# A gated AdaLN block: weights' scan and denominators ahead of v, and a quotient by VectorE's reciprocal in quarters

### What does this kernel compute?

```python
h = _layernorm(x) * (1 + ca) + sa
# mixing part
qkv = _rms(h) @ w_qkv.T
q, k, v = jnp.split(qkv, 3, axis=-1)
q, k = _rms(q), _rms(k)
w = jnp.exp(k)
kv_cum = jnp.cumsum(w * v, axis=1)
w_cum = jnp.cumsum(w, axis=1)
y = jax.nn.sigmoid(q) * (kv_cum / (w_cum + 1e-06))
u, g = jnp.split(y @ w_swiglu.T, 2, axis=-1)
x = x + ga * (h + u * jax.nn.silu(g) @ w_out.T)
# feed-forward part
h = _layernorm(x) * (1 + cb) + sb
x = x + gb * ((jax.nn.silu(h @ w_gate.T) * (h @ w_up.T)) @ w_down.T)
```

### Which lines change?

The scan of the weights (`sum_weights`) is taken out of `weigh` and put, with the denominators, ahead of v's arrival; its result goes to a buffer of its own (`k_sum`) for chunks 1 to 3, and the denominator to `q_fm` instead of a PSUM bank. For these chunks the guess, GpSimd's product and the Newton step go; VectorE takes the reciprocal of the denominator in four pieces of 128x256, one in each of four tiles, and one product (`divide_y`) gives y. Chunk 0 keeps the guess. With it the diff moves other work: chunk 2's statistics and normalisation from the end of block 0 to its begin and middle, its squares and scaling in block 1 from tiles 1 and 3 to tiles 0 and 1, `take_out` and low halves to other places in the order, the feed-forward gate vector from VectorE to GpSimd, and GpSimd's folding and splitting of the feed-forward weights behind two new waits (`hs_ok` 4 and `x2_ok` 1). The sums of squares are issued on TensorE ahead of the scan block's first tile, in blocks 2 and 4.

```diff
--- before.py
+++ after.py
@@ -70,7 +70,7 @@
     return b in SCAN_IN and j in EARLY[b == 0]
 
 
-EARLY = {True: (0, 2, 3, 4, 5), False: (0, 4)}
+EARLY = {True: (0, 2), False: (0,)}
 PARTS = "kqv"
 
 
...
@@ -257,8 +258,14 @@
         def v_bank(c, f):
             return out_ps[1 - f] if c == 0 else tr_ps[f]
 
-        def den_bank(c, f):
+        def y_bank(c, f):
             return gate_ps[f] if c == 0 else tr_ps[f]
+
+        def den_of(c, f):
+            return gate_ps[f][:, :] if c == 0 else q_fm[:, f, :]
+
+        def k_sum_of(c, f):
+            return (k_fm if c == 0 else k_sum)[:, f, :]
 
         block = ctx.enter_context(nc.Block())
 
@@ -496,23 +503,24 @@
             for t in range(NB * J):
                 b, j = divmod(t, J)
                 hidden_tile(t)
-                if b in SCAN_IN and j == (2 if b == 0 else 0):
+                if b == 0 and j == 2:
                     sums(SCAN_IN[b])
+                if b in PROJECT_IN and j == 4:
+                    transit_h(PROJECT_IN[b])
+                if b in PROJECT_IN and j == 5 and BLOCKS[b - 1][0] == MIX:
+                    transit_x(BLOCKS[b - 1][1])
                 if t >= LAG:
                     down_tile(t - LAG)
+                if j == J - 1 and b + 1 in SCAN_IN:
+                    sums(SCAN_IN[b + 1])
                 if b in SCAN_IN:
                     if j == (3 if b == 0 else 1):
                         project_v(SCAN_IN[b])
                 elif j == 0 and b - 1 in SCAN_IN and b > 1:
                     transit_x(BLOCKS[b - 2][1])
                 elif b in PROJECT_IN:
-                    c = PROJECT_IN[b]
-                    if j == 4:
-                        transit_h(c)
-                    if j == 5 and BLOCKS[b - 1][0] == MIX:
-                        transit_x(BLOCKS[b - 1][1])
                     if j in (5, 6):
-                        project("kq"[j - 5], c)
+                        project("kq"[j - 5], PROJECT_IN[b])
                 else:
                     if j == 6 and BLOCKS[b - 1][0] == MIX:
                         transit_x(BLOCKS[b - 1][1])
...
@@ -593,21 +606,21 @@
 
                 for f in range(KD):
                     act.wait_ge(den_ok, KD * c + f + 1)
-                    nc.scalar.activation(k_fm[:, f, :], den_bank(c, f)[:, :], ACT.Ln).then_inc(ln_ok, 1)
+                    nc.scalar.activation(k_sum_of(c, f), den_of(c, f), ACT.Ln).then_inc(ln_ok, 1)
                     act.wait_ge(ln_ok, KD * c + f + 1)
-                    nc.scalar.activation(k_fm[:, f, :], k_fm[:, f, :], ACT.Exp, scale=-1.0).then_inc(guess_ok, 1)
+                    nc.scalar.activation(k_sum_of(c, f), k_sum_of(c, f), ACT.Exp, scale=-1.0).then_inc(guess_ok, 1)
 
             def y_high(c):
                 if c >= 2:
                     act.wait_ge(up_full, J * (BLOCKS.index((MIX, c - 2)) + 1))
                 for f in range(KD):
                     act.wait_ge(y_ok, KD * c + f + 1)
-                    nc.scalar.activation(y_hi[c % 2][:, f, :], den_bank(c, f)[:, :], ACT.Copy).then_inc(y_hi_ok, 1)
+                    nc.scalar.activation(y_hi[c % 2][:, f, :], y_bank(c, f)[:, :], ACT.Copy).then_inc(y_hi_ok, 1)
 
             def h_squares(c, tokens=range(TT)):
 
                 if c >= 2:
-                    act.wait_ge(sum_full, KD * c)
+                    act.wait_ge(y_ok, KD * c)
                 if c == 1:
                     for f in range(KD):
                         act.wait_ge(tr_full[f], turn("h", 0) + 1)
...
@@ -721,7 +734,7 @@
 
             for t in range(NB * J + 1):
                 b, j = divmod(t, J)
-                if t >= 1 and not split_early(t - 1):
+                if t >= 1 and t != 2 and not split_early(t - 1):
                     hi_tile(t - 1)
                 if t < NB * J:
                     silu_tile(t)
@@ -731,31 +744,27 @@
                     if j == 0:
                         take_squares("q", 1)
                         hi_tile(0)
-                    if j in (3, 4):
-                        hi_tile(t)
                     if j == 1:
                         for n in range(5, J):
                             split_down_hi(MIX, n)
                     if j == 3:
                         act.wait_ge(ffn_in, 48)
-                    if j in (3, 4, 7):
-                        split_up_hi(FFN, (3, 4, 7).index(j))
+                    if j in (3, 4, 5):
+                        split_up_hi(FFN, j - 3)
                 if b in SCAN_IN:
                     c = SCAN_IN[b]
                     if j == (2 if b == 0 else 0):
                         nc.scalar.preload_act_table_set(LN_EXP)
-                        rms_factor(c, 0)
-                        rms_factor(c, 1)
+                        if b == 0:
+                            hi_tile(1)
+                        rms_factors(c)
                         hi_tile(t)
                         exp_k(c)
                         exp_q(c)
+                        if b == 0:
+                            token_rstd(2)
                         nc.scalar.preload_act_table_set(SILU)
-                    if j == (5 if b == 0 else 4):
-                        hi_tile(t)
-                        nc.scalar.preload_act_table_set(LN_EXP)
-                        recip_guess(c)
-                        nc.scalar.preload_act_table_set(SILU)
-                    if j == (6 if b == 0 else 5):
+                    if j == (7 if b == 0 else 5):
                         y_high(c)
                 if j == 1 and b - 1 in SCAN_IN and b >= 2:
                     take_x(BLOCKS[b - 2][1])
@@ -767,7 +776,7 @@
                             split_down_hi(FFN, n)
                 if b in PROJECT_IN:
                     c = PROJECT_IN[b]
-                    if j == (1 if b == 1 else 2):
+                    if j == (0 if b == 1 else 2):
                         h_squares(c)
                     if j == 4:
                         take_h(c)
@@ -873,13 +882,19 @@
                 dve.wait_ge(v_full, n)
                 nc.vector.scalar_tensor_tensor(out=v_fm[:, f, :], in0=v_bank(c, f)[:, :], scalar=-1.0, in1=k_fm[:, f, :],
                                                op0=ALU.mult, op1=ALU.mult).then_inc(v_used, 1)
-                dve.wait_ge(v_used, n)
-                link(nc.vector.tensor_tensor_scan(k_fm[:, f, :], one_col[:, :].to_broadcast([P, CH]), k_fm[:, f, :],
+                if c == 0:
+                    dve.wait_ge(v_used, n)
+
+            def sum_weights(c, f):
+
+                dve.wait_ge(w_ok, KD * c + f + 1)
+                link(nc.vector.tensor_tensor_scan(k_sum_of(c, f), one_col[:, :].to_broadcast([P, CH]), k_fm[:, f, :],
                                                   carry[:, 0, f:f + 1], ALU.mult, ALU.add))
-                later(nc.vector.tensor_copy(carry[:, 0, f:f + 1], k_fm[:, f, CH - 1:CH]))
+                later(nc.vector.tensor_copy(carry[:, 0, f:f + 1], k_sum_of(c, f)[:, CH - 1:CH]))
 
             def numerator(c, f):
 
+                dve.wait_ge(v_used, KD * c + f + 1)
                 link(nc.vector.tensor_tensor_scan(v_fm[:, f, :], one_col[:, :].to_broadcast([P, CH]), v_fm[:, f, :],
                                                   carry[:, 1, f:f + 1], ALU.mult, ALU.add))
                 nc.vector.tensor_copy(carry[:, 1, f:f + 1], v_fm[:, f, CH - 1:CH]).then_inc(num_ok, 1)
@@ -892,22 +907,40 @@
                 if c == 0 and f == 1:
                     dve.wait_ge(gate_raw_ok, 1)
                 settle()
-                nc.vector.scalar_tensor_tensor(out=den_bank(c, f)[:, :], in0=q_fm[:, f, :], scalar=1.0, in1=k_fm[:, f, :],
+                nc.vector.scalar_tensor_tensor(out=den_of(c, f), in0=q_fm[:, f, :], scalar=1.0, in1=k_sum_of(c, f),
                                                op0=ALU.add, op1=ALU.mult).then_inc(den_ok, 1)
 
-            def newton(c, f):
-
-                bank = den_bank(c, f)[:, :]
+            def den_by_guess(c, f):
+
                 dve.wait_ge(guess_ok, KD * c + f + 1)
-                link(nc.vector.tensor_tensor(bank, bank, k_fm[:, f, :], ALU.mult))
+                dve.wait_ge(v_used, KD * c + f + 1)
+                later(nc.vector.tensor_tensor(y_bank(c, f)[:, :], den_of(c, f), k_sum_of(c, f), ALU.mult))
+
+            def reciprocal_of_den(c, f, half):
+
+                dve.wait_ge(den_ok, KD * c + f + 1)
+                part = q_fm[:, f, half * (CH // 2):(half + 1) * (CH // 2)]
+                later(nc.vector.reciprocal(part, part))
+
+            def divide_y(c, f):
+
+                settle()
+                dve.wait_ge(num_ok, KD * c + f + 1)
+                nc.vector.scalar_tensor_tensor(out=y_bank(c, f)[:, :], in0=v_fm[:, f, :], scalar=-1.0, in1=q_fm[:, f, :],
+                                               op0=ALU.mult, op1=ALU.mult).then_inc(y_ok, 1)
+
+            def finish_y(c, f):
+
+                settle()
                 dve.wait_ge(ng_ok, KD * c + f + 1)
+                bank = y_bank(c, f)[:, :]
```

(113 more changed lines are left out.)

### Where does the old version spend its time?

The page is one execution under the profiler, slowest core; times in us unless marked ns, Lnnn a source line. Parts: engine busy times, 40 slices in busy tenths (PEclk is TensorE's granted clock), DMA queues, the critical chain, the costliest instruction groups (busy, mean ns, idle before and its releaser), DMA issues.

```text
span 365.9 us, 4871 instructions
## 1 busy us (share of the span) xinstructions
PE 338.3 (92%) x1828; PEld 288.6 (79%) x1828; DVE 223.4 (61%) x403; ACT 179.8 (49%) x331; POOL 98.0 (27%) x97
## 2 busy tenths in 40 slices
PE   5997999969959999997999999997999999999996
PEld 4866878848747887885878888786888888888885
DVE  4898677994895646879563354879263346334333
ACT  4799785566325666272543467264333223252321
POOL 1572793048999210021614000021000001000000
PEclk9998999989998999998999999998999999999999
DMA  7992000000000000000010000000010000001001
GB/s 275 399 418 87 0 2 0 0 2 1 1 2 1 0 2 0 0 2 0 2 58 0 2 1 0 2 0 2 0 57 2 0 2 1 0 3 57 2 0 57
DMA packets 6487, 13.15 MB, mean 36 GB/s; under 512 B 576, under 2 KB 4672, under 8 KB 5952
## 3 DMA queue, kind: packets, MB, share of 16 engines
q1 hardware_dynamic: 6176, 12.32, 8.9%
q10 hardware_dynamic: 288, 0.52, 0.4%
HBM read 10.75 MB, written 2.10 MB: 35 GB/s over the span
## 4 chain that ended last, share of the span: by engine, by line
PE 52%; DVE 24%; ACT 13%; issue 5%; POOL 3%; DMA 1%; DVEq 0%; ACTq 0%; POOLq 0%
PE out_ps L459 5%; PE out_ps L460 5%; PE out_ps L461 5%; PE up_ps L437 5%; PE up_ps L442 5%; PE up_ps L438 5%; PE gate_ps L438 5%; PE gate_ps L437 5%; PE gate_ps L442 5%; DVE up_ps L944 3%; DVE hid_lo L949 3%; DVE v_fm L883 2%; DVE tok L922 2%; DVE x_tok L823 2%; DVE hs_tok L830 2%
## 5 line engine op out<-in xcount | busy, mean ns | idle before, releaser
L944 DVE TENSOR_TENSOR up_ps<-up_ps,silu 128x512 f32<-128x512 f32 x64 | 44.5, 696 | 70.0 <-PE up_ps L442 62.1
L665 ACT ACTIVATE hid_hi<-up_ps 128x512 fp32r<-128x512 f32 x64 | 38.2, 597 | 80.5 <-DVE up_ps L944 80.5
L659 ACT ACTIVATE silu<-gate_ps 128x512 f32<-128x512 f32 x64 | 38.2, 597 | 53.5 <-PE gate_ps L442 53.3
L949 DVE TENSOR_TENSOR hid_lo<-up_ps,hid_hi 128x512 fp32r<-128x512 f32 x64 | 43.9, 685 | 33.4 <-ACT hid_hi L665 33.3
L459 PE MATMUL out_ps<-mix_down_hi,hid_hi 128*128 128x256 f32 x128 | 36.4, 284 | 1.9 <-DVE tok L922 1.9
L459 PE MATMUL out_ps<-ffn_down_hi,hid_hi 128*128 128x256 f32 x128 | 36.7, 287 | 1.4 <-DVE tok L922 1.4
L1150 POOL TENSOR_TENSOR v_fm<-v_fm,k_fm 128x512 f32<-128x512 f32 x8 | 10.3, 1312 | 100.4 <-ACT k_fm L598 100.4
L460 PE MATMUL out_ps<-ffn_down_lo,hid_hi 128*128 128x256 f32 x128 | 36.7, 287 | 0.0
L461 PE MATMUL out_ps<-ffn_down_hi,hid_lo 128*128 128x256 f32 x128 | 36.5, 285 | 0.0
L460 PE MATMUL out_ps<-mix_down_lo,hid_hi 128*128 128x256 f32 x128 | 36.3, 284 | 0.0
L461 PE MATMUL out_ps<-mix_down_hi,hid_lo 128*128 128x256 f32 x128 | 36.2, 283 | 0.0
(11 more groups left out here) (200 smaller groups left out, 787.9 us busy)
## 6 DMA issues: line engine op xcount, KB each, us to landing
ffn_up_raw<-wffn_up SPq DMA_DIRECT2D x2, 1024.0 KB, 16.9
out<-tok SPq DMA_DIRECT2D x8, 256.0 KB, 2.3
tok<-x SPq DMA_DIRECT2D x3, 512.0 KB, 21.5
mix_up_raw<-wmix_up SPq DMA_DIRECT2D x1, 1536.0 KB, 11.5
ffn_down_raw<-wffn_down SPq DMA_DIRECT2D x1, 1024.0 KB, 19.9
wqkv_raw<-wqkv SPq DMA_DIRECT2D x3, 256.0 KB, 6.0
mix_down_raw<-wmix_out SPq DMA_DIRECT2D x1, 768.0 KB, 12.8
wmod<-wmod SPq DMA_DIRECT2D x1, 768.0 KB, 14.1
```

Source lines behind the costliest of these rows:

```text
L659: nc.scalar.activation(silu[:, t % 2, :], gate_ps[t % 2][:, :], ACT.Silu).then_inc(silu_ok, 1)
L665: nc.scalar.activation(hid_hi[:, t % HS_SLOTS, :], up_ps[t % 2][:, :], ACT.Copy).then_inc(hid_hi_ok, 1)
L944: nc.vector.tensor_tensor(up_ps[t % 2][:, :], up_ps[t % 2][:, :], silu[:, t % 2, :], ALU.mult).then_inc(hid_ok, 1)
L949: nc.vector.tensor_tensor(hid_lo[:, s, :], up_ps[t % 2][:, :], hid_hi[:, s, :].bitcast(f32), ALU.subtract).then_inc(hid_lo_ok, 1)
```

### How fast was the old version?

| what | before |
|---|---|
| device time, median of 3 (lowest, highest) | 366.49 us (366.4, 368.37) |
| the profiled execution: its own time, its span | 367.74 us, 365.9 us |
| mean granted TensorE clock, share of 2.4 GHz | 0.977 |
| busy: TensorE, VectorE, ScalarE, GpSimd | 338.3, 223.4, 179.8, 98.0 us |
| TensorE's waits in all: up bank for a low half of VectorE; gate bank for y of ScalarE | 8.7 us (4 times); 3.0 us (2 times) |
| VectorE per instruction: product and low half of a tile; each of the Newton step's two | 696 and 685 ns; 694 and 700 ns |
| VectorE per instruction: scan of a numerator, of the weights | 1275 ns, 1313 ns |

### Faster or slower?

Run time went down by 4.5%.

The changed kernel takes 350.87 us (349.69 to 350.98) where the kernel before takes 366.56 us in the same rounds: a ratio of 0.955, 95% interval 0.952 to 0.959. That is 15.7 us less; the forecast was 362.5 us, range 355 to 370. The two profiled executions differ a little more, 365.9 against 349.1 us of span, so the trace spreads 16.8 us.

What follows compares the result with a forecast made beforehand. The prediction took TensorE to starve because VectorE is late where the change acts. Its terms, -7 us, +3 us for y and zero in the scan blocks, gave -4 us, from 366.5 to 362.5 us, range 355 to 370.

Steps and rivals of the forecast that it cites:

- Block 1: Tiles starved by VectorE's stretched scaling of chunk 2 and normalisation of chunk 0; earlier normalisation and GpSimd waiting save 7 us.
- Chunk 1's y: Four reciprocals enter a stretch with VectorE already busy 16.5 of 20 us, so y for the next block comes 3 us later.
- The scan blocks of chunks 2 and 3: Added VectorE time set against the shorter chain through ScalarE and GpSimd: zero change.
- a quarter costs over 2 us and VectorE becomes the limit: Reciprocal tiles exceed 4.18 us, TensorE stalls 2 to 3 us more in three scan blocks: 370 us; slower 0.30.

### Why was the prediction wrong?

The direction was right; the time, 350.9 us, lies below the range of 355 to 370 us, and the gain of 15.7 us is four times the 4 us forecast. The main cause of the outcome: the kernel before had two separate losses, GpSimd stretching VectorE's instructions in block 1, and a chain of the quotient over three engines in the scan blocks of chunks 2 and 3. Taking both out of the kernel before, with nothing else of the change, gave 352.7 us where it took 367.5 (with the quotient left out for these chunks y is another value, so that this run prices the loss and is no replacement). In the traces the gain is 16.8 us, 12.8 more than forecast: 8.8 of them come from the scan blocks, 2.5 from chunk 1's y and 1.4 from block 1.

- **Block 1, forecast -7 us, measured -8.4 us: right.** The step was that VectorE's scaling and normalisation were stretched (1.64 and 1.28 us each where 0.35 and 0.41 us are usual) since GpSimd worked at the same time, and that TensorE starved behind them. Holding GpSimd back alone brought them to 346 and 407 ns and took 6.2 us off the kernel. The normalisations' 1.28 us is also what each of GpSimd's eight splits took in that stretch (10.25 us in all), so each of these VectorE instructions seems to have waited for one of GpSimd's; the scaling's first half ran beside a longer instruction of 2.40 us. The prediction also has chunk 2's normalisation a block earlier; it moved from 82.1 to 60.6 us, within block 0, and in the run that held GpSimd back, without that move, most of the gain was there. The Trainium skill (SBUF — State Buffer, section "SBUF: two separate sides") says that the two engines share a port pair, which GpSimd, or VectorE in some modes or with two inputs from SBUF, holds for a whole instruction while the other is blocked; the trace agrees, with 1.28 us on both sides, though no run shows the mode of these VectorE instructions.

- **Chunk 1's y, forecast +3 us, measured +0.5 us.** The step was that four reciprocals in VectorE's busy stretch before block 1 make y late. VectorE did go from 16.5 to 19.8 us busy of the 20 us from 56 to 76 us, and each reciprocal took 1.74 us, more than the 1.5 us allowed. But the same stretch lost the five instructions of the feed-forward gate vector, 3.6 us, now on GpSimd, chunk 2's statistics, 1.8 us, now earlier, and 3.3 us in which VectorE had waited for ScalarE. The last product of y ended at 79.4 us, where it had ended at 79.2, and TensorE waited 1.8 us for y instead of 3.0. The forecast counted the added work and not what left the stretch. The 0.5 us itself is less than executions differ by: in the runs built on the changed kernel, with the same code up to there, tile 10 started between 89.5 and 91.4 us.

- **The scan blocks of chunks 2 and 3, forecast 0, measured -4.4 us each pair: the step that failed.** The step set VectorE's added time (four reciprocals, measured at 1.74 us each, 7 us a chunk) against the shorter chain through ScalarE and GpSimd as if they were of one kind, and put the difference at nothing without a price for either. They are not of one kind. VectorE fully busy cost little: from 140 to 153 us it was busy 12.93 of 13 us, and TensorE waited once, 0.7 us, for a low half behind a reciprocal, since it needs a low half only for the up product two tiles on. The chain did cost 2.5 us of waiting in each scan block, and the lowered clock behind it: each engine took its instructions in the program's order, and what stood behind the chain, the silu of tile 5 on ScalarE and the product and low half of tile 5 on VectorE, were on the path. Left out, with everything else of the kernel before in place, the quotient gave 7.6 us; with Ln, Exp and Newton step put back into the changed kernel in place of the reciprocals it cost 6.8 us.

- **What in the chain cost.** With the quotient's chain put back into the changed kernel, so that the denominators were ready early, ScalarE never waited and GpSimd was done in time, two table loads of 1.28 us and four activations still held the silu back by 5.1 us, more than the 4.18 us of a tile. The low half of tile 5 came 2.8 us later than with the reciprocals, one half of it from the later product and the other from the two more products that the Newton step takes on VectorE. In the kernel before, VectorE waited 1.5 us in the chain for ScalarE and GpSimd, and the silu of tile 5 was done only 0.4 us ahead of the chain's last product, so that taking out VectorE's waits alone could have gained little. How its 4.4 us divide between ScalarE's block, the waits and the added products was not separated. The Trainium skill (ScalarE: Activation LUTs, section "What ACT_TABLE_LOAD costs") gives about 1283 ns for a load and a drain of about 1380 ns on top; the trace shows the 1.28 us, with the load 0.02 us behind the activation ahead of it and the next activation 0.01 us after the load's end, and no drain to be seen.

- **The rival, "a quarter costs over 2 us and VectorE becomes the limit", did not come.** A quarter took 1.74 us. It was close all the same: a tile with a reciprocal and a scan kept VectorE for 4.17 us (from 140.77 to 144.94), just inside the 4.18 us of a tile, and the tile after it, with a reciprocal alone, for 2.80 us. The early scan is what makes that bearable: with the weights' scan and the denominators back behind v, the changed kernel lost 6.6 us with y made in tile 7, and 4.5 us with y made in tile 6. Ahead of v they use time in which y's lead is not yet at stake.

What is left, 1.7 us between the spans of the kernel with both losses out (350.8 us) and the changed one (349.1 us), was not tried by itself. The traces show where it lies: TensorE waited 3.1 us for the sums of `take_out` and 3.1 us for y in the former, 0.4 and 1.8 us in the latter, which in turn waited 2.5 us for low halves instead of 0.2.

### What carries over to other kernels?

Time added to an engine and time waited in an engine's order are not to be set against each other: here VectorE was 99% busy for 13 us and held TensorE up by 0.7 us, since its results were due only two tiles on, whereas the chain that went out to two engines and back held up what stood behind it on ScalarE and on VectorE. Before pricing a change, list for each engine what stands in order behind the piece that goes, and when it was due. And where a short VectorE instruction takes a multiple of its usual time, look for GpSimd beside it first: moving GpSimd's work by some microseconds won 6 us here.

### What did the hardware show beyond that?

VectorE's reciprocal of 128x256 float32 in SBUF takes 1742 ns, against 347 ns of a plain scaling of that shape and 1275 ns of a scan of 512 elements; both of these rows were there to be read, and neither bounds it. The mean granted clock rose from 0.977 to 0.990 in the profiled executions: with the holes of TensorE from 104 to 118 us gone the clock there is 1.00 where it was 0.88, so that a hole closed gave back more than its idle time.
